# Spilled batches stored behind earlier table blocks, and six staged gathers put ahead of iteration 0

**Profile.** One profiled execution on the slowest core, in us unless ns is written; L12 is line 12 of the kernel. 1 busy time (PEld: TensorE's weight loads), 2 busy tenths in 40 slices (PEclk: granted clock), 3 DMA queues, 4 the chain that ended last, 5 costly groups with the idle time before them and its releaser, 6 DMA issues.

```text
span 4085.6 us, 58075 instructions
## 1 busy us (share of the span) xinstructions
PE 2974.0 (73%) x9559; PEld 1969.2 (48%) x9559; DVE 1402.8 (34%) x2808; ACT 505.1 (12%) x942; POOL 2903.8 (71%) x3093
## 2 busy tenths in 40 slices
PE   8998677877788777767766666666666666666669
PEld 3444455555555544444444444444444444444447
DVE  6886222323223222222223333333333333333332
ACT  3333000101001000000011111111111111111110
POOL 1677777777777777777777777777777777777740
PEclk9999799999999878888888788888788878887889
DMA  6999444666655444444444343443443443434426
GB/s 195 330 327 329 126 146 146 185 194 187 197 170 179 141 136 140 131 140 140 127 128 117 114 117 114 117 116 115 117 116 115 116 117 114 117 114 117 116 81 181
DMA packets 281431, 615.68 MB, mean 151 GB/s; under 512 B 79643, under 2 KB 156165, under 8 KB 268806
## 3 DMA queue, kind: packets, MB, share of 16 engines
q0 software_dynamic: 147072, 401.80, 33.8%
q1 hardware_dynamic: 119042, 200.53, 14.2%
q10 hardware_dynamic: 14980, 10.48, 0.8%
HBM read 467.20 MB, written 145.35 MB: 150 GB/s over the span
## 4 chain that ended last, share of the span: by engine, by line
POOL 48%; issue 21%; PE 15%; DVE 9%; DMA 6%; ACT 0%; POOLq 0%; DVEq 0%; ACTq 0%; SPq 0%
POOL messages L681 47%; PE ps_sum L1647 7%; DMA messages<-table,rows_now 6%; PE ps_q L1551 4%; PE ps_q L1846 2%; DVE onehot L1150 2%; DVE onehot L1145 2%; DVE rows_now L1238 1%; DVE h_block L1316 1%; DVE stats L1038 0%; DVE xn L1053 0%; PE ps_q L1692 0%; DVE h_block L1322 0%; DVE carry L1324 0%; DVE newton L1044 0%
## 5 line engine op out<-in xcount | busy, mean ns | idle before, releaser
L681 POOL DMA_INDIRECT messages<-table,rows_now x2728 | 2582.6, 947 | 831.7 <-issue 805.8
L1647 PE MATMUL ps_sum<-messages,onehot 128*128 128x256 f32 x5984 | 1804.5, 457 | 934.5 <-DMA messages<-table,rows_now 889.6
L1647 PEld LDWEIGHTS ps_sum<-messages,onehot 128*128 128x128 f32 x5984 | 1301.1, 226 | 1418.7 <-DMA messages<-table,rows_now 1039.5
L1551 PE MATMUL ps_q<-w_rel,x_t 128*128 128x512 f32 x1568 | 692.9, 595 | 0.3 <-ACT x_t L824 0.3
L1316 DVE TENSOR_TENSOR h_block<-ps_sum,carry 128x256 f32<-128x256 f32 x98 | 41.6, 424 | 1250.4 <-PE ps_sum L1647 1219.4
L1551 PEld LDWEIGHTS ps_q<-w_rel,x_t 128*128 128x128 f32 x1568 | 296.5, 192 | 334.7 <-issue 319.6
L1239 DVE TENSOR_TENSOR onehot<-ps_tr,edge_col 128x2048 f32<-128x2048 f32 x196 | 448.9, 2291 | 0.0
L681 POOL DMA_INDIRECT messages<-table,edge_row x264 | 250.4, 949 | 179.4 <-DMA table<-table_out 82.4
L1066 DVE TENSOR_TENSOR table_out<-ps_q,bias 128x512 f32<-128x512 f32 x196 | 135.5, 691 | 386.5 <-PE ps_q L1551 383.1
L1322 DVE TENSOR_TENSOR h_block<-h_block,ps_sum 64x256 f32<-64x256 f32 x98 | 41.6, 425 | 628.4 <-PE ps_sum L1647 628.4
L844 ACT ACTIVATE table_out<-table_out 128x512 f32<-128x512 f32 x196 | 118.4, 626 | 491.8 <-DVE table_out L1066 275.8
(11 more groups left out here) (214 smaller groups left out, 1435.9 us busy)
## 6 DMA issues: line engine op xcount, KB each, us to landing
table<-table_out SPq DMA_DIRECT2D x96, 1024.0 KB, 4.9
carried<-table SPq DMA_DIRECT2D x3968, 1.0 KB
carried<-table ACTq DMA_DIRECT2D x3968, 1.0 KB
messages<-table,rows_now POOLq DMA_INDIRECT x2728
spilled_messages<-messages SPq DMA_DIRECT2D x44, 512.0 KB, 6.2
messages<-spilled_messages SPq DMA_DIRECT2D x176, 128.0 KB, 2.9
w_rel<-slice_weights_t SPq DMA_DIRECT2D x50, 256.0 KB, 3.7
slice_weights_t<-weights_t SPq DMA_DIRECT2D x49, 256.0 KB, 2.4
```

What stands on the lines that cost most here:

```text
L681: pool.indirect_dma_start(out=target, out_offset=None, in_=table, in_offset=bass.IndirectOffsetOnAxis(ap=rows, axis=0)).then_inc(semaphore ...
L1551: last = mm(ps_q[c][:, :], x_t[:, slot, k * P:(k + 1) * P], w_rel[:, k, c * bank:(c + 1) * bank], start=(k == 0), stop=(k == 1))
L1647: last = mm(ps_sum[h][:, 0:dim], onehot[:, h, t, :], source, start=(t == 0), stop=(t == tiles[-1]))
```

**Old kernel.**

- median of 3 runs: 4095.47 us (4094.83 to 4096.21)
- the profiled execution's own time: 4087.68 us
- its span: 4085.6 us
- TensorE matmul busy: 2974.0 us (73%)
- GpSimd busy: 2903.8 us (71%)
- VectorE busy: 1402.8 us (34%)
- ScalarE busy: 505.1 us (12%)
- mean granted TensorE clock: 0.871
- chain that ended last: POOL 48%, issue 21%, PE 15%, DVE 9%, DMA 6%

**Computes.**

```python
def _rgcn_layer(x, W, b, src, dst, edge_type, num_nodes):
    xt = jnp.einsum('ni,rio->rno', x, W)          # the table: 6250 nodes x 8 relations x 256
    msg = jax.nn.relu(xt[edge_type, src] + b)     # one row for each of 200000 edges
    return jax.ops.segment_sum(msg, dst, num_segments=num_nodes)
...
edge_index = jnp.stack([src, dst])
x = x + _L0_gnn_ref(_layernorm(x, axis=-1), W0, b0, W1, b1, edge_index, edge_type_8)   # two such layers
x = x + _L0_ffn_ref(_layernorm(x, axis=-1)[None], ...)[0]                              # slice attention
```

**Patch.** The first spilled batch of part t follows table block 7, 17, 27 or 38 in SyncE's order, in place of 9, 20, 31 or 40; the other ten batches of a part follow it at the same distances. On GpSimd the six gathers into `stage` of part 3 are issued straight after the spilled tiles of that part, as for the other parts; before, they came behind iteration 0. The twelve gathers into `res` of part 3 stay behind iteration 0.

```diff
-SPILL_AFTER = (9, 20, 31, 40)
+SPILL_AFTER = (7, 17, 27, 38)
...
                 pool.wait_ge(s_listed, t + 1)
                 wait_stored(stored)
                 gather_spilled(t, stored)
+                gather_free(t, stored)
                 if t < QUAD - 1:
-                    gather_free(t, stored)
                     gather_kept(t, stored)
             for h in range(HALVES):
...
                 for part in range(bounded, parts):
                     pool.wait_ge(s_listed, part + 1)
                     first_gather(table1, None, h, part)
-            gather_free(QUAD - 1, BLOCKS_BY_PART[QUAD - 1])
             gather_kept(QUAD - 1, BLOCKS_BY_PART[QUAD - 1])
```

**Outcome.** The kernel needs nearly the same time, 0.39% less.

The kernel takes 4078.59 us (median of 6 runs, 4074.14 to 4080.29) where the kernel before takes 4095.15 us (6 runs, 4093.09 to 4096.21): a ratio of 0.9961, with a 95% interval of 0.9951 to 0.9971. That is 16.6 us less.

What follows compares the result with a forecast made beforehand. It took GpSimd's issue of gathers, 1.25 us each, to bound the kernel from about 80 us on. From 4095.5 us, -19 us of ring waits and +2 us at block 45 made -17 us: 4079 us, range 4075 to 4088.

Steps and rivals of the forecast that it cites:

- GpSimd sets the pace from about 80 us on, so an earlier GpSimd moves the end by as much: GpSimd from about 80 us: one gather per 1.25 us, almost no other wait, unless it meets data that isn't ready.
- Both ring waits vanish or nearly so: GpSimd's two waits for the ring of spilled tiles, 10.46 and 8.53 us, together 19.0 us, would go or nearly so.
- The six staged gathers are no work less, but fill the time in which block 45 is not there yet: GpSimd before iteration 0's bounded gathers: six moved gathers, 7.5 us, fill time otherwise spent standing before table block 45.
- 1 to 3 us of wait at block 45: GpSimd before iteration 0's bounded gathers: a wait of 1 to 3 us allowed for table block 45.
- the forecast 381: GpSimd, with the six gathers ahead, would need table block 45 at about 381 us, about when it has landed.
- Iteration 0 complete some 11 us sooner, the staged tiles some 17: GpSimd's gathers ahead of the loops: iteration 0 complete some 11 us sooner, the staged tiles some 17 us.
- The sum for the end: End of the kernel: -19 us of ring waits plus 2 us of wait at block 45, -17 us.
- SyncE holds back table stores by some 3 us, and two buffers absorb most of it: SyncE, first three rounds: waiting for a second batch delays a table store some 3 us at several blocks, mostly absorbed.
- The forecast's strongest way to slower: 24 blocks each losing 1.5 us on TensorE: block 45 36 us later, end 4112 us; slower by over 0.2% 0.04.

**Why the prediction was right.**

The main cause of the 16.6 us is that GpSimd no longer waits for ring slots, the buffers into which it gathers tiles that SyncE then stores to DRAM: its idle time for these stores fell from 19.0 to 1.5 us, and its first gather of the loops (the part that begins when the tiles gathered ahead are done) moved from 480.10 to 463.80 us, 16.3 us. From there on the gathers follow each other every 1.25 us in both kernels, so the end moved with them. TensorE's mean granted clock is not the cause: it was 0.871 before and 0.879 after, but 0.882 with only the six gathers moved, and that kernel took 4096.28 us. The prediction was 4079 us; 4078.59 us were measured. That they lie this close is in part luck: the runs of the changed kernel spread over 6 us, and small misses in the steps below cancelled.

- *GpSimd sets the pace from about 80 us on, so an earlier GpSimd moves the end by as much.* This held, to within some 2 us. With only the stores moved, the loops' first gather came 7.6 us later than in the changed kernel and the median 5.5 us later; with only the six gathers moved it was 16 and 18 us, and with the stores of the second to fourth part put back 20 and 19 us. With the second part's stores two blocks sooner still it was 17 and 16 us, but some 5 of these 17 us came before anything that this edit touches. A gather's bar on GpSimd is 0.95 us long and the next gather begins 1.25 us after it began, while one gather landed only 2.72 us after its start; so what paces the kernel is the row of bars, not the landing. The Trainium skill ("Perfetto Trace Analysis", section "DMA Instruction — SWDGE (GPSIMD)") says that the bar of such a DMA ends when its descriptors have been made, not when its data has moved. The trace agrees: the bar of 0.95 us was over well before the landing at 2.72 us.

- *Both ring waits vanish or nearly so.* They did: 10.46 and 8.53 us before, 1.5 us in all after. Moving the stores of one part was not enough: with only the first part's stores moved, the second wait grew from 8.53 to 18.63 us and the kernel took 4097.93 us. Whether the third and fourth part's stores had to move as well was not run by itself.

- *The six staged gathers are no work less, but fill the time in which block 45 is not there yet.* Most gathers of iteration 0 need table block 45. With the stores moved and the gathers left in their place, GpSimd stood 7.34 us at that block and the kernel took 4084.07 us; with the gathers moved and the stores left, it took 4096.28 us. So by the medians about 11 us of the gain need the stores alone, and the other 5.5 us need both parts; by the start of the loops in single executions it was 8.7 and 7.6 us.

- *1 to 3 us of wait at block 45.* It was 0.5 us. Block 45 was stored 4.1 us later than before, and GpSimd came to it at 383.1 us instead of the forecast 381, so the two met. Two misses that cancelled made the wait this short.

- *Iteration 0 complete some 11 us sooner, the staged tiles some 17.* It was 8.8 and 16.4 us: the later first gather, the rest of the ring waits and the half microsecond at block 45, 2.9 us together, were not in the 11. The sum for the end had 2 us of wait in their place.

- *SyncE holds back table stores by some 3 us, and two buffers absorb most of it.* This term was sized too small: block 10 was stored 7.4 us later than before, ScalarE waited 28.1 us for table buffers where it had waited 2.1, and the table was made 4.2 us later; some 0.9 us of the 7.4 and of the 4.2 was there before the first moved store. It cost about half a microsecond, because GpSimd had 7.5 us of other gathers to make until block 45 was there. The forecast's strongest way to slower, block 45 coming 36 us later, was far from what happened: it came 4.1 us later. How near this lies to the other side was shown by storing the second round behind block 15 in place of 17: the table came another 17 us later, of which some 5 us were a later start of that execution, and the kernel took 4094.80 us, as long as before. While SyncE there waited for a batch's gathers until 171.10 us, the store of block 16, which had nothing to do with that batch, stayed behind it until 176.66 us. The Trainium skill ("DMA: Bandwidth & Descriptors", section "Anatomy of one DMA — SWDGE (gpsimd) path") says, in its account of GpSimd's path but of DMA in general, that a wait for a semaphore is made by the issuing sequencer ahead of the dispatch. The trace of SyncE's queue agrees: its next table store came only after the wait, at 176.66 us.

**What to carry to other kernels.**

When a ring's slots are emptied by a queue that also carries other stores, the place of each emptying store in that queue's order decides who waits: too late and the filler of the ring stands, too soon and the queue itself stands and holds up everything behind it; here two to four blocks too late, or two too soon in a single round, cost all of the 16 us. Look at every round, since the wait taken out of the first round here was met again in the second. And ask what the bottleneck will run into once it comes sooner, and have work ready that doesn't need it: moving six gathers was worth nothing by itself and 5.5 us beside the other half of the change.

**What the runs showed that was not expected.**

The loop gathers took 947 ns each in the profiled executions of the kernel before and of the one with the stores alone, and 949 to 950 ns in the other four, with the same work; over 2728 of them that is some 7 us, nearly half of what the change is worth. The two at 947 ns are just the two kernels that keep the six gathers behind iteration 0, so moving these gathers may itself cost this much. That is not shown: with only the gathers moved the median was about 1 us above that of the kernel before, within the noise. What sets the few nanoseconds was not tried. For a change of this size the start of a stage in the trace (463.80 for 480.10 us) says more than the span of two single executions, as long as what came ahead of the edit is compared too: in one execution it was 5 us late.
